# Unread TensorE products placed through the history stage of a recommender kernel

## What was changed

Ten unread products follow `add_rows` in the loop over a tile's middle groups. Four are placed behind each of the two halves of `layer1_own`, and four behind the second half of `place_keys`. Forty, as a loop of ten times four, stand ahead of the first tile. All write the region that `keep_busy` already uses, bank 0 of PSUM. The small tile `rank`, which VectorE reads in `find_places`, moves from bank 0 to bank 4. A call of `keep_busy(4)` is 4 products, with 8 product records and 8 weight-load records.

```diff
-        rank = ps[:, 0, 2 * P:2 * P + TILES]
+        rank = ps[:, 4, BINS * TILES:(BINS + 1) * TILES]
...
+            BETWEEN = 4
+            IN_LOOP = 10
             for t in range(TILES):
                 begin.append(end_of(pe, t))
                 g0, g1 = begin[t] >> 2 if t else 0, begin[t + 1] >> 2
+                if t == 0:
+                    with pe.Fori(0, 10):
+                        keep_busy(4)
                 pe.wait_ge(last_ready, t + 1)
...
                 add_rows(g0 + 2, t, False)
                 layer1_own(t, range(0, 4))
+                keep_busy(BETWEEN)
                 add_rows(g0 + 3, t, False)
                 layer1_own(t, range(4, M1))
+                keep_busy(BETWEEN)
                 with pe.Fori(g0 + 4, g1) as g:
                     add_rows(g, t, False)
+                    keep_busy(IN_LOOP)
                 if t + 2 < TILES:
                     place_keys(t + 2, 1)
+                    keep_busy(BETWEEN)
                 if t == TILES - 1:
                     keep_busy(8)
                 add_rows(g1, t, True)
```

## The program it belongs to

```python
items_emb = item_table[items]                 # 2048 x 128
user_emb  = user_table[users]                 # 2048 x 128
hist_emb  = user_table[history_users]         # 2048 x 100 x 128; indices beyond the table are clamped
scores = einsum('bhd,bd->bh', hist_emb, user_emb)
user_his_emb = einsum('bh,bhd->bd', scores, hist_emb)
x = concatenate([items_emb, user_his_emb, user_emb], axis=1)      # 2048 x 384
x = dice(batchnorm(x @ W1 + b1, g1, be1), a1)                     # 2048 x 1024
x = dice(batchnorm(x @ W2 + b2, g2, be2), a2)                     # 2048 x 512
return x @ W3 + b3                                                # 2048 x 1
```

## The kernel as it stood

| | |
|---|---|
| time, median of 3 runs | 1028.94 us (1028.44 to 1030.0) |
| profiled execution | 1033.6 us, span 1031.8 us, mean granted TensorE clock 0.748 |
| TensorE products / weight loads | 659.0 us (64%) / 609.7 us (59%), 3681 of each |
| VectorE, ScalarE, GpSimd | 525.2, 357.9, 500.0 us |
| the history stage | to about 840 us of the span |
| granted clock from 120 to 840 us | 0.66 to 0.74 in the stretches of 100 us |
| granted clock after 840 us | 1.00, then 0.94 |
| gathers | 432, mean 951 ns of GpSimd each, 1.25 us from one to the next in a burst |

### Profiler output for the unedited kernel

One profiled execution on the slowest core, in us unless ns is written; L12 is line 12 of the kernel. 1 busy time (PEld: TensorE's weight loads), 2 busy tenths in 40 slices (PEclk: granted clock), 3 DMA queues, 4 the chain that ended last, 5 costly groups with the idle time before them and its releaser, 6 DMA issues.

```text
span 1031.8 us, 17110 instructions
## 1 busy us (share of the span) xinstructions
PE 659.0 (64%) x3681; PEld 609.7 (59%) x3681; DVE 525.2 (51%) x1349; ACT 357.9 (35%) x869; POOL 500.0 (48%) x562
## 2 busy tenths in 40 slices
PE   4455565647383737565657375666566469999976
PEld 4354554537383736465557374665556468888866
DVE  8454444334352625353544364443535538999556
ACT  2012222223231414132323132232223348786464
POOL 6545444454545454636354544544454525370055
PEclk8666575857666766668677676777677689999989
DMA  7111111111111111101111111111111100000000
GB/s 210 44 31 36 32 35 34 39 41 32 41 32 41 29 44 27 44 25 45 26 42 33 40 30 33 42 34 34 37 38 32 37 18 2 0 1 1 0 1 1
DMA packets 17240, 34.64 MB, mean 34 GB/s; under 512 B 8104, under 2 KB 8400, under 8 KB 17168
## 3 DMA queue, kind: packets, MB, share of 16 engines
q0 software_dynamic: 14208, 29.13, 11.1%
q1 hardware_dynamic: 2960, 4.67, 1.4%
HBM read 33.76 MB, written 0.01 MB: 33 GB/s over the span
## 4 chain that ended last, share of the span: by engine, by line
PE 41%; issue 19%; another core or an unknown queue 17%; ACTq 9%; ACT 5%; DVE 5%; POOL 2%; DMA 0%; DVEq 0%; PEldq 0%; POOLq 0%; SPq 0%
PE ps L1398 14%; PE ps L1451 9%; PE ps L1317 6%; PE ps L1333 5%; ACTq L1169 4%; ACT scaled L1169 3%; PE ps L1385 2%; ACTq L1188 2%; POOL h L548 2%; ACTq L370 1%; PE ps L1407 1%; ACTq L369 1%; PE ps L1338 1%; DVE work L926 1%
## 5 line engine op out<-in xcount | busy, mean ns | idle before, releaser
L489 POOL DMA_INDIRECT rows<-in_L_rec_user_table_dram,slot_idx x432 | 411.0, 951 | 396.5 <-ACT scaled L1169 267.2
L1398 PE MATMUL ps<-ident,scaled 128*128 128x128 f32 x984 | 215.7, 384 | 229.0 <-ACT scaled L1169 172.6
L1398 PEld LDWEIGHTS ps<-ident,scaled 128*128 128x128 f32 x984 | 189.5, 280 | 251.8 <-issue 233.8
L1169 ACT ACTIVATE scaled<-rows,work 128x128 f32 (+1 forms) x492 | 176.3, 401 | 289.7 <-remote 183.2
L773 DVE TENSOR_TENSOR prod<-rows,ps 128x512 f32<-128x512 f32 x122 | 83.7, 686 | 176.6 <-POOLq L496 89.1
L652 DVE SCALAR_TENSOR_TENSOR h<-ps,col_no 128x1024 f32<-128x1024 f32 x32 | 39.0, 1223 | 153.1 <-ACT ranked L1136 95.5
L1451 PE MATMUL ps<-h,w 128*128 128x256 f32 (+1 forms) x576 | 113.6, 356 | 1.2 <-DVE h L980 1.2
L1317 PE MATMUL ps<-wide,h 128*128 128x104 f32 x512 | 101.3, 377 | 15.0 <-issue 12.1
L1317 PEld LDWEIGHTS ps<-wide,h 128*128 128x128 f32 x512 | 97.9, 291 | 18.2 <-issue 18.1
L1451 PEld LDWEIGHTS ps<-h,w 128*128 128x128 f32 x576 | 99.5, 190 | 13.4 <-issue 1.4
L779 DVE TENSOR_REDUCE work<-prod 128x512 f32 (+1 forms) x122 | 83.6, 686 | 44.9 <-issue 32.9
(11 more groups left out here) (206 smaller groups left out, 791.3 us busy)
## 6 DMA issues: line engine op xcount, KB each, us to landing
rows<-in_L_rec_user_table_dram,slot_idx POOLq DMA_INDIRECT x432
w<-in_L_rec_W_dram SPq DMA_DIRECT2D x1, 2048.0 KB
w<-in_L_rec_W_dram SPq DMA_DIRECT2D x1, 1536.0 KB
h<-in_r_history_users_dram SPq DMA_DIRECT2D x2, 400.0 KB, 3.7
wide<-in_L_rec_user_table_dram,own_idx POOLq DMA_INDIRECT x5
wide<-in_L_rec_item_table_dram,own_idx POOLq DMA_INDIRECT x5
last_row<-in_L_rec_user_table_dram SPq DMA_DIRECT2D x1, 64.0 KB, 3.5
last_item<-in_L_rec_item_table_dram SPq DMA_DIRECT2D x1, 64.0 KB, 3.4
```

Source lines behind the costliest of these rows:

```text
L489: nc.gpsimd.indirect_dma_start(rows[:, s, :], None, user_table, bass.IndirectOffsetOnAxis(slot_idx[:, s:s + 1], 0)).then_inc(landed[s], 16)
L1169: nc.scalar.activation(scaled[:, j, :], rows[:, bass.ds((g & (GROUPS - 1)) * GROUP + j, 1), :], ACT.Copy, scale=score[:, bass.ds(g * GROUP ...
L1398: nc.tensor.matmul(pooled_ps, scaled[:, j, :], ident[:, :], start=False, stop=False, skip_group_check=True).then_inc(slot_summed, 1)
```

## A guess before measuring

It took GpSimd's gathers to set the history stage's pace. A clock return of 16 to 24 us, less 5 us lost ahead of the first tile, was said to leave about 13 us, so 1016 us, between 992 and 1042.

## Measured

New time over old: 1.0455, so slower.

| | before | after |
|---|---|---|
| median | 1029.47 us (8 runs) | 1076.57 us (1073.63 to 1080.56, 8 runs) |
| ratio | | 1.0455, 95% interval 1.0435 to 1.0476 |
| span of the profiled execution | 1031.8 us | 1077.9 us |
| mean granted clock of the span | 0.748 | 0.836 |
| TensorE product records | 3681, busy 659.0 us | 4989, busy 798.2 us |

The change made the kernel 47 us slower. It did raise the clock: in the stretches of 100 us between 200 and 800 us the granted clock went from 0.66 to 0.74 up to 0.80 to 0.83, and the useful products took 73 us less of TensorE. The loss lies in the history stage: from the last gather's start to the end the two profiled executions take 200.6 and 202.8 us.

The account below looks back on a forecast made before the run.

Parts of the forecast that it names:

- none of it on the path: History stage: added products mostly fit while GpSimd issues twelve gathers (15 us) and TensorE would be idle; none counted.
- The clock: Tile's end: busier TensorE holds the higher clock more often, returning 1.0 us and perhaps half again in 16 tiles, 16 to 24 us.
- The forty products ahead of the first tile: Before the first tile: about 10 to 20 us, overlapping the first keys' sorting and gathers; 5 us taken as lost.
- the prediction's sum: Whole kernel: clock return of 16 to 24 us, less 5 us lost, said to leave about 13 us.
- The way to the other side: Each tile: longer TensorE code delays products ScalarE waits for by 1 us, no clock won; 1045 us; slower had chance 0.33.

## Review

### Why the prediction was wrong

The main cause of the 47 us: the unread products stand in TensorE's one stream ahead of work that others wait for, and the stream had no spare time where they were put. GpSimd, which issues the gathers and sets the pace, waited 320.7 us for ScalarE to free ring buffers, where it had waited 267.2 us; all its idle time ahead of gathers grew by 43.7 us, of the 46.1 us by which the profiled span grew. With the same unread columns in 370 instead of 1308 records the kernel took 1044.76 us, and that wait was 278.4 us.

- **The step that failed: most of the added products fit into a burst in which "TensorE would be idle", so "none of it on the path".** The prediction set the added products, 12 a tile and 10 more for each turn of its loop (43 turns in 16 tiles), against a burst of twelve gathers (15 us) and took the burst for free time. It isn't. In a burst of eight of the kernel before, TensorE has 50 records in the first 6.1 us and 2 in the next 5.9 us, ScalarE none; in the after-kernel 49 in 6.3 us and then 3 in 6.1 us. TensorE's idleness late in such a burst is a halt in which its instructions drip and ScalarE's all but stop, and filler put into it doesn't run there either. It runs in the good six microseconds, in place of useful records: in one burst 38 of 46 were unread. The useful ones come after the next pause, and the bursts went from 49 to 56, those of twelve gathers from 10 to 1. The chain of work that ended last hinted at it: TensorE had 41% of it before the change, although GpSimd seemed to set the pace.
- **The clock: right in kind and more than predicted, and it didn't help enough.** The prediction had the higher clock return 16 to 24 us. The granted clock rose from 0.748 to 0.836, and the useful products took 581.3 instead of 654.1 us of TensorE. With the columns cut to 8, which leaves the records and their weight loads but gives no clock (0.706), the kernel took 1123.38 us. That is 47 us above the changed kernel, a part of which are the fillers' own records at the lower clock (264.1 us against 216.9 us). So, as an estimate from these two runs, the records cost 95 us without the clock, and the clock returned half of that. The estimate is somewhat high, because the clock of that run was even below the 0.748 of the kernel before. By its own terms the prediction's sum should have gained 15 us (the middle of 16 to 24, less 5), and it said 13; that slip decides nothing.
- **The forty products ahead of the first tile, taken as 5 us lost:** they were not run alone. The loop's ten products alone cost 33.7 us, the other three places alone 8.0 us, and 5.4 us of the 47.1 us are left for the forty and for what the parts do together.
- **The way to the other side was named, and priced three times too low.** The prediction had TensorE reach the products that ScalarE waits for 1 us a tile later, with no clock won, so 1045 us. Measured was 3 us a tile in 16 tiles, with the clock won. Its sign in the profile is ScalarE's copy of the ranked keys, which a TensorE product had been seen to release once before, after 3.8 us (106.5 us of its waits nothing visible had ended), and which now waits 130.8 us for `place_keys`.

By number or by time: with all the unread columns in fewer products of up to 512, three in each turn of the loop, these took 183.3 us of TensorE and cost 16 us; the same few products with 128 columns took 79.6 us and cost 13 us, at a lower clock (0.778 against 0.847). Ten of 128 columns in the loop alone cost 33.7 us. Forty semaphore increments in their place, which never touch the array but take 6.0 us to issue, cost 175 us. So the columns matter least while they buy clock, and every instruction counts by its time in the stream.

What stays open is why TensorE's and ScalarE's instructions drip, mostly from six microseconds after a burst's first gather to two or three after its last. It isn't a lack of DMA engine time (0.17 busy in the good and in the bad half). The DMA view of 497 to 506 us, which holds ScalarE's halt, has gathers' packets alone,

```profile
DMA packets 199, 0.40 MB, mean 45 GB/s; under 512 B 101, under 2 KB 101, under 8 KB 199
q0 software_dynamic: 199, 0.40, 16.6%
```

and no line of an instruction queue. That is the rule: from 6.5 us after the first gather of a burst of seven or more to 1.5 us after its last, such stretches make up 34% of the time between 94 us and the last gather in the kernel before and 29% after the change, but only 3 of 52 and 2 of 57 packets of the two instruction queues start in them. This does not rule code loading out. Engines that stand still may ask for no code, or code may not get through while gathers are under way; the traces look the same for both. Over the whole span the packets of queue 8 went from 31 to 37. The Trainium skill ("Runtime: NRT & Kernel Launch", the section on instruction fetch mechanics) says that code streams in by blocks of 16 KiB and that crossing into the next is mostly hidden. The packets of queue 8 (0.61 MB in 37) agree with the size; whether the crossing is hidden in these halts no run here shows. Whether fewer gathers in a burst, or gathers issued further apart, would lift the halt was not tried.

### What to carry to other kernels

Before filling an engine's idle time, ask whether the idleness is a wait for data or a time in which nothing can be issued: put windows over it and see whether other engines' instructions thin out at the same moment. In an engine's in-order stream filler is free only where nobody waits for what stands behind it; between two handovers, as here, it cost time in every turn. If the clock is what is wanted, buy it with few wide products: 370 records of up to 512 columns gave about the same clock (0.847) as 1308 of 128 (0.836), with a third of the loss, but still a loss of 16 us here.

### What the runs showed of the hardware that was not expected

- While GpSimd issues eight indirect gathers at 1.25 us each, TensorE gets a median of 47 product records (6.1 us) from the first gather on, then one in about 1.4 us until two to three microseconds after the last; ScalarE halts with it. The eight kernels showed medians of 46 to 48 records and 5.9 to 7.0 us. It is no law of every burst: with records of 8 columns at half clock, 0.21 us apart, TensorE passed 80 records without such a gap in 14 bursts.
- The halt holds up instructions that never touch the array: semaphore increments, with a median of 51 ns each, took up to 728 ns.
- Hardly any packet of the instruction queues starts late in a burst: 3 of 52 before the change and 2 of 57 after it, in about a third of the time.
- Twenty float32 product records of 8 columns against a 128-column identity take 4.28 us at half clock, hardly less than twenty of 128 columns (4.92 us).
- Semaphore increments of TensorE's sequencer come 0.15 us apart, so 40 of them (6.0 us) hold its stream up longer than ten float32 products of 128 columns (3.06 us, as the clock rose).
